# Sums of squares from rounded parts in a cross attention, and products of zeros at the head of a decoder kernel

**Trace summary.** How to read it: one execution, slowest core, us unless ns; L and a number is a source line. 1 busy time by engine, 2 the same in 40 slices (tenths; PEclk the granted TensorE clock), 3 DMA queues, 4 the chain that set the end, 5 groups by cost and what they waited for, 6 DMA issues and landing times.

```text
span 1465.4 us, 24334 instructions
## 1 busy us (share of the span) xinstructions
PE 1408.6 (96%) x7634; PEld 1177.6 (80%) x7634; DVE 1095.3 (75%) x2490; ACT 856.5 (58%) x2151; POOL 610.7 (42%) x639
## 2 busy tenths in 40 slices
PE   7999999999999989999999999989999999999997
PEld 6788888887788867787778778768888888888875
DVE  4797666687688977766776776767787788887885
ACT  4556555655223157656755755647677677677661
POOL 4555444434022137556655755434243242242221
PEclk9999999999999999999999999989999999999999
DMA  8011110112122241330321221310012012012000
GB/s 323 1 73 72 73 72 4 68 33 101 58 87 91 109 146 43 110 120 30 130 100 57 100 102 58 129 72 30 15 72 87 15 73 86 15 72 78 1 0 30
DMA packets 30134, 107.73 MB, mean 74 GB/s; under 512 B 3847, under 2 KB 13191, under 8 KB 22104
## 3 DMA queue, kind: packets, MB, share of 16 engines
q1 hardware_dynamic: 30040, 106.58, 19.9%
HBM read 97.07 MB, written 9.50 MB: 73 GB/s over the span
## 4 chain that ended last, share of the span: by engine, by line
PE 62%; DVE 15%; issue 10%; POOL 6%; ACT 4%; DMA 1%; POOLq 0%; SPq 0%; DVEq 0%; ACTq 0%
PE bank L186 11%; PE bank L187 11%; PE bank L188 11%; PE bank L1629 7%; PE bank L1796 3%; POOL yss L1429 2%; PE bank L316 2%; PE bank L1811 2%; PE bank L285 2%; PE bank L1817 2%; PE bank L339 2%; PE bank L1813 2%; PE bank L1754 1%; POOL tmp L159 1%; PE bank L1253 1%
## 5 line engine op out<-in xcount | busy, mean ns | idle before, releaser
L159 POOL TENSOR_TENSOR tmp<-tmp,sin 128x512 f32<-128x512 f32 x80 | 112.1, 1401 | 210.5 <-ACT tmp L152 210.5
L188 PE MATMUL bank<-wo_low,att_high 128*128 128x512 f32 x384 | 150.6, 392 | 0.0
L2108 DVE SCALAR_TENSOR_TENSOR logit<-bank,qss,amask 128x512 f32<-128x512 f32 x128 | 91.0, 747 | 60.1 <-PE bank L188 58.9
L2014 POOL TENSOR_TENSOR qss<-qss,half 128x4 f32<-128x4 f32 x32 | 34.8, 1090 | 200.5 <-DVE qss L2094 200.5
L1629 PE MATMUL bank<-kT,wg 128*128 128x256 f32 x512 | 112.9, 383 | 2.9 <-ACT prob L1663 2.9
L1915 ACT ACTIVATE prob<-logit,rmax 128x512 f32<-128x512 f32 x128 | 91.6, 719 | 38.6 <-DVE rmax L2112 38.6
L1629 PEld LDWEIGHTS bank<-kT,wg 128*128 128x128 f32 x512 | 98.0, 192 | 16.7 <-ACT prob L1663 3.3
L186 PE MATMUL bank<-l_wo_high,att_high 128*128 128x512 f32 x256 | 104.6, 409 | 1.8 <-DVE att_low L1513 1.1
L187 PE MATMUL bank<-xT_high,wq_low 128*128 128x512 f32 x256 | 103.0, 402 | 0.0
L187 PE MATMUL bank<-l_wo_high,att_low 128*128 128x512 f32 x256 | 99.8, 390 | 0.0
L1929 ACT ACTIVATE p_high<-bank 128x512 fp32r<-128x512 f32 x128 | 70.1, 597 | 47.2 <-PE bank L1796 46.8
(11 more groups left out here) (285 smaller groups left out, 4447.5 us busy)
## 6 DMA issues: line engine op xcount, KB each, us to landing
wq<-in_l_wq SPq DMA_DIRECT2D x16, 1024.0 KB, 5.8
wo<-in_l_wo SPq DMA_DIRECT2D x16, 1024.0 KB, 4.9
wkv<-in_l_wkv SPq DMA_DIRECT2D x16, 512.0 KB, 5.7
wg<-in_l_wg SPq DMA_DIRECT2D x8, 1024.0 KB, 4.8
wq<-in_x_wq SPq DMA_DIRECT2D x8, 1024.0 KB, 7.2
wo<-in_x_wo SPq DMA_DIRECT2D x8, 1024.0 KB, 4.9
kT<-in_x_wkv SPq DMA_DIRECT2D x8, 512.0 KB, 4.2
kv_keys<-logit SPq DMA_DIRECT2D x8, 512.0 KB, 4.6
```

What stands on the lines that cost most here:

```text
L159: eng.tensor_tensor(halves(tmp[4 + j % 2]), halves(tmp[2 + j % 2]), per_batch(sin), ALU.mult).then_inc(sem(f"{l}_sinp"), 1)
L188: return eng.matmul(dst, a_high, b_low, start=False, stop=stop)
L2108: dve.scalar_tensor_tensor(logit[s % 2][:, c, :], bank[3 + c][:, :], qss[p][:, 1, h, 2 * b + c:2 * b + c + 1], amask[:, c, :], ALU.mult, A ...
```

**Timings so far.**

| | before |
|---|---|
| median of 3 runs | 1465.16 us (1463.89 to 1466.05) |
| profiled execution, its own time | 1467.3 us |
| its span | 1465.4 us |
| TensorE busy | 1408.6 us (96% of the span) |
| VectorE busy | 1095.3 us (75%) |
| ScalarE busy | 856.5 us (58%) |
| GpSimd busy | 610.7 us (42%) |
| GpSimd, subtractions of low parts in the cross attention, and powers of the queries' sums (32) | 1.27 to 1.3 us, and 1.09 us, each |

**Computes.**

```python
def _rmsnorm(x, w):
    xf = x.astype(jnp.float32)
    var = jnp.mean(xf * xf, axis=-1, keepdims=True)
    return (xf * jax.lax.rsqrt(var + EPS)).astype(x.dtype) * w
q = (hidden_states @ Wq.T).reshape(bsz, q_len, H, HD).transpose(0, 2, 1, 3)
k = (cross_attention_states @ Wk.T).reshape(bsz, kv_len, KVH, HD).transpose(0, 2, 1, 3)
v = (cross_attention_states @ Wv.T).reshape(bsz, kv_len, KVH, HD).transpose(0, 2, 1, 3)
q = _rmsnorm(q, q_norm_w)
...
k = _rmsnorm(k, k_norm_w)
scale = 1.0 / np.sqrt(HD)
scores = jnp.einsum('bhqd,bhkd->bhqk', q, k) * scale
scores = scores + attention_mask[:, :, :, :kv_len]
probs = jax.nn.softmax(scores.astype(jnp.float32), axis=-1).astype(q.dtype)
out = jnp.einsum('bhqk,bhkd->bhqd', probs, v)
```

**Patch.** The squares of a head's queries are split as the other operands are: ScalarE copies them to a rounded part, GpSimd subtracts for the rest, and TensorE sums both against two rounded columns of ones, with two fp32r products for each of the four row tiles in place of one float32 product. VectorE reads every other column of the sums. At the head, VectorE sets a tile to zero and TensorE multiplies it ten times (128 x 128 by 256 columns, float32) ahead of the first value products; and the first keys' weights are split by ScalarE and VectorE in place of GpSimd. Some semaphores are joined under one name, with the counts they then have.

```diff
--- before.py
+++ after.py
@@ -268,6 +268,8 @@
 
             return (p, s // GH, s % GH) if s >= 0 else (1 - p, 1, STEPS + s - GH)
 
+        FILLERS = 10
+
         def l0_tensor(pe):
             def key(n, freed):
                 pe.wait_ge(sem("split"), l0_wk_ready(n))
@@ -397,9 +399,11 @@
                     out_split(pe, "l0", bank[L0_LATE[0]], 2, [3], w)
                     out_split(pe, "l0", bank[L0_LATE[1]], 3, [3], w)
 
+            pe.wait_ge(sem("filled"), 2)
+            for _ in range(FILLERS):
+                pe.matmul(bank[5][:, 0:L], tmp[6][:, 0:P], tmp[6][:, 0:L], start=True, stop=True)
             pe.wait_ge(sem("ld_xT"), 2 * 16)
             value(0, 0, (0, 1, 2, 3))
-            pe.wait_ge(sem("low_part"), KC)
             key(0, None)
             query(0, 0, 0, bank[0], None)
             query(0, 0, 1, bank[1], ("l0_cosp", 1))
@@ -491,6 +495,8 @@
             act.wait_ge(sem("ld_xT"), 2 * 16)
             for c in range(KC):
                 act.activation(l0_xT[0][c][:, :], xT[:, c, :], ACT.Copy).then_inc(sem("high_part"), 1)
+            act.wait_ge(sem("l0_wkv0"), 16)
+            act.activation(l0_wk[0][:, :, :], wkv[0][:, :, 0:HD], ACT.Copy).then_inc(sem("split"), 1)
             act.wait_ge(sem("l0_wq0"), 16)
             for c in range(KC):
                 act.activation(wq_high[0][:, c, :], wq[0][:, c, :], ACT.Copy).then_inc(sem("high_part"), 1)
@@ -539,7 +545,6 @@
                     rope_sin_part(pool, "l0", n, 3)
 
             pool.wait_ge(sem("ld_xT"), 2 * 16)
-            split_keys(0, 0)
             pool.wait_ge(sem("ld_const"), 6 * 16)
             for j in range(3):
                 rope_sin_part(pool, "l0", 0, j)
@@ -639,10 +644,14 @@
                         residual_add(dve, "l0", g, t, bank[L0_LATE[t - 2]])
                     ln_stats(dve, 0, 1, "l0_added", 4 * g)
 
+            dve.memset(tmp[6][:, 0:L], 0.0).then_inc(sem("filled"), 1)
             for c in range(KC):
                 dve.wait_ge(sem("high_part"), c + 1)
                 dve.tensor_tensor(l0_xT[1][c][:, :], xT[:, c, :], l0_xT[0][c][:, :].bitcast(F32), ALU.subtract)\
                    .then_inc(sem("low_part"), 1)
+            dve.wait_ge(sem("split"), 1)
+            dve.tensor_tensor(l0_wk[1][:, :, :], wkv[0][:, :, 0:HD], l0_wk[0][:, :, :].bitcast(F32), ALU.subtract)\
+               .then_inc(sem("split"), 1)
             for c in range(KC):
                 dve.wait_ge(sem("high_part"), KC + c + 1)
                 dve.tensor_tensor(wq_low[0][:, c, :], wq[0][:, c, :], wq_high[0][:, c, :].bitcast(F32),
@@ -683,7 +692,7 @@
 
         def ln_gpsimd(pool, n, k):
             pool.wait_ge(sem("ln_var"), 2 * n + k + 1)
-            pool.wait_ge(sem("half"), 1)
+            pool.wait_ge(sem("filled"), 2)
             pool.tensor_tensor(lnr[:, 1, 2 * k:2 * k + 2], lnr[:, 0, 2 * k:2 * k + 2], half[:, 0:2], ALU.pow)\
                 .then_inc(sem("ln_rstd"), 1)
 
@@ -1710,6 +1719,10 @@
         k_high = [over(f"k_high{i}", [P, B * C], f"kT{i}") for i in range(2)]
         k_low = [over("k_low0", [P, B * C], "klow0"), over("k_low1", [P, B * C], "wmix")]
 
+        sq_high = [over(f"sq_high{i}", [P, T], "identb", i * T * 4) for i in range(2)]
+        sq_low = [over(f"sq_low{i}", [P, T], f"tmp{2 + i}") for i in range(2)]
+        unit = over("unit", [P, 2], "win")
+
         def high_chunk(act, done, high, t, c):
             act.activation(high[:, c, :], t[:, c, :], ACT.Copy).then_inc(sem(done), 1)
 
@@ -1735,6 +1748,9 @@
         def x_step(p, s):
 
             return (p, s // GH, s % GH) if s >= 0 else (1 - p, 1, STEPS + s - GH)
+
+        def ffn_chunk(c):
+            return x_wo_chunk(NG - 1, KC - 1, True) + c + 1
 
         def x_tensor(pe):
             def query(m, p, h, freed):
@@ -1750,9 +1766,12 @@
 
             def query_sums(m, h):
                 pe.wait_ge(sem("x_qlow"), 4 * m + h + 1)
+                pe.wait_ge(sem("x_sqlow"), 4 * m + h + 1)
                 for t in range(NT):
-                    last = pe.matmul(bank[h % 2][:, t:t + 1], tmp[2 + h % 2][:, t * P:(t + 1) * P],
-                                     ones[:, 0:1], start=True, stop=True)
+                    rows_ = slice(t * P, (t + 1) * P)
+                    dst = bank[h % 2][:, 2 * t:2 * t + 2]
+                    pe.matmul(dst, sq_high[h % 2][:, rows_], unit[:, :], start=True, stop=False)
+                    last = pe.matmul(dst, sq_low[h % 2][:, rows_], unit[:, :], start=False, stop=True)
                 last.then_inc(sem("x_qss"), 1)
 
             def turn_keys(m, p, half_, turned):
@@ -1892,6 +1911,8 @@
                 if due(4 * m + h - 1):
                     act.wait_ge(sem("x_qss"), 4 * m + h - 1)
                 act.activation(tmp[2 + h % 2][:, :], bank[h % 2][:, :], ACT.Square).then_inc(sem("x_q"), 1)
+                act.wait_ge(sem("x_q"), 4 * m + h + 1)
+                act.activation(sq_high[h % 2][:, :], tmp[2 + h % 2][:, :], ACT.Copy).then_inc(sem("x_sqhigh"), 1)
 
             def high_values(m, p, half_):
                 if half_ == 0:
@@ -1971,9 +1992,9 @@
                     if s in (6, 7) and last_group:
                         act.wait_ge(sem("ld_ffn"), 16 * 5)
                         for c in (2 * s - 12, 2 * s - 11):
-                            high_chunk(act, "ffn_high", wq_high[0], wq[0], c)
+                            high_chunk(act, "x_high", wq_high[0], wq[0], c)
                         if s == 7:
-                            act.activation(lora_high[:, :, :], loraA[:, :, :], ACT.Copy).then_inc(sem("ffn_high"), 1)
+                            act.activation(lora_high[:, :, :], loraA[:, :, :], ACT.Copy).then_inc(sem("x_high"), 1)
                     if s < 2:
                         query(g, p, s + 2)
                     if s in (4, 5) and not last_group:
@@ -1989,6 +2010,7 @@
                     turned(7)
                     headed(7)
 
+            act.activation(unit[:, :], ones[:, 0:2], ACT.Copy)
             query(0, 0, 0)
             query(0, 0, 1)
             for half_ in range(2):
@@ -2009,7 +2031,14 @@
                 .then_inc(sem("x_krms"), 1)
 
         def x_gpsimd(pool):
+            def squares_rest(m, h):
+                pool.wait_ge(sem("x_sqhigh"), 4 * m + h + 1)
+                pool.tensor_tensor(sq_low[h % 2][:, :], tmp[2 + h % 2][:, :], sq_high[h % 2][:, :].bitcast(F32),
+                                   ALU.subtract).then_inc(sem("x_sqlow"), 1)
+
             def query_pow(m, p, h):
+                if h >= 2 or not (isinstance(m, int) and m == 0):
+                    squares_rest(m, h)
                 pool.wait_ge(sem("x_qmean"), 4 * m + h + 1)
                 pool.tensor_tensor(qss[p][:, 1, h, :], qss[p][:, 0, h, :], half[:, :], ALU.pow)\
                     .then_inc(sem("x_qrms"), 1)
@@ -2052,12 +2081,14 @@
                     query_weights(g + 2, p, (0, 1, 2, 3))
                 if last_group:
                     for c in range(KC):
-                        pool.wait_ge(sem("ffn_high"), c + 1)
-                        low_chunk(pool, "ffn_low", wq_high[0], wq_low[0], wq[0], c)
-                    pool.wait_ge(sem("ffn_high"), KC + 1)
+                        pool.wait_ge(sem("x_high"), ffn_chunk(c))
+                        low_chunk(pool, "x_split", wq_high[0], wq_low[0], wq[0], c)
+                    pool.wait_ge(sem("x_high"), ffn_chunk(KC))
                     pool.tensor_tensor(lora_low[:, :, :], loraA[:, :, :], lora_high[:, :, :].bitcast(F32),
-                                       ALU.subtract).then_inc(sem("ffn_low"), 1)
-
+                                       ALU.subtract).then_inc(sem("x_split"), 1)
+
+            for h in range(2):
+                squares_rest(0, h)
             query_pow(0, 0, 0)
             query_pow(0, 0, 1)
             low_values(0, 0)
@@ -2091,7 +2122,7 @@
             def query_mean(m, p, h):
 
                 dve.wait_ge(sem("x_qss"), 4 * m + h + 1)
-                dve.tensor_scalar(qss[p][:, 0, h, :], bank[h % 2][:, 0:NT], HD * 1e-5, None, ALU.add)\
+                dve.tensor_scalar(qss[p][:, 0, h, :], bank[h % 2][:, 0:2 * NT:2], HD * 1e-5, None, ALU.add)\
                    .then_inc(sem("x_qmean"), 1)
 
             def body(g, p, last_group):
@@ -2207,7 +2238,7 @@
         def ffn_tensor(pe):
             def low_rank(k):
                 pe.wait_ge(sem("low_part"), FFN_LOW + 2 * k + 2)
-                pe.wait_ge(sem("ffn_low"), KC + 1)
+                pe.wait_ge(sem("x_split"), ffn_chunk(KC))
                 cols = slice(k * L, (k + 1) * L)
                 for c in range(KC):
                     last = product(pe, bank[LOW_BANKS[k]][0:NR, 0:L], (lora_high[:, c, :], lora_low[:, c, :]),
@@ -2219,7 +2250,7 @@
                 pe.wait_ge(sem("ln_xT"), NT * 4 + t + 1)
                 for c in range(KC):
                     if t == 0:
-                        pe.wait_ge(sem("ffn_low"), c + 1)
+                        pe.wait_ge(sem("x_split"), ffn_chunk(c))
```

(6 more changed lines are left out.)

**Estimate beforehand.** TensorE was taken to bound the cross attention, busy 189.31 of 190 us. Head -2.6, start +1.2, step 5 waits +7.0 and sums -1.3 gave +4.3 us, so 1469 us, range 1459 to 1473.

**After the run.** The edit cost 0.65% of the run time.

The changed kernel took 1476.65 us (median of 5 runs, 1472.94 to 1477.69) beside 1465.16 us before (by now 5 runs, 1463.89 to 1469.21): ratio 1.0065, 95% interval 1.0047 to 1.0083, so slower, by 0.65% (the two medians alone are 11.5 us or 0.78% apart). The spans of the two profiled executions are 1474.8 and 1465.4 us; the 9.4 us between them are what the traces have to show.

The account below looks back on a forecast made before the run.

Parts of the forecast that it names:

- The wait in step 5: Cross attention, step 5 of a group: TensorE's sums wait 1.0 us for GpSimd's subtraction in seven groups, +7.0 us.
- The head of the kernel: Kernel's first microseconds: zeros bring value products to full speed, keys' weights are split sooner, queries' weights then limit, -2.6 us.
- The sums themselves: Cross attention, eight records a head: no saving, at most 0.08 us a head, 2.5 us over 32 heads; half entered, -1.3 us.
- The start of the cross attention: Start of that stage: ScalarE copy and GpSimd subtraction replace a 0.7 us wait for the low part, about +1.2 us.
- The rival that rounded weights load in half the time: Cross attention sums: 0.4 us less a head, 13 us in all, kernel at 1457 us; chance of faster 0.27.

**Why the prediction was wrong.**

The main cause of the slowdown is one place in GpSimd's queue. A group is eight steps over four heads. In step 5 of every group but the last, the new subtraction for the next group's first head stood behind three chunks of output weights, although its input was ready 1.4 us earlier (1133.46 against 1134.85 us). TensorE, which had no slack there, waited for it: it fell behind by about 1.2 us in each of six groups and 0.7 us in the first, 8.0 us of the 9.4 us between the two traces. With only that subtraction moved ahead of the third chunk the kernel took 1.0005 times the time of the kernel before (0.9988 to 1.0022), where the change took 1.0065 times (1.0047 to 1.0083); by the traces the move took 7.7 of the 8.0 us away.

The prediction named this wait and forecast slower, but its 1469 us, +4.3 us, was too little, and its upper bound of 1473 us was passed by the 1476.65 us measured. Its steps, against the traces:

- The wait in step 5, forecast at 1.0 us in seven groups, +7.0 us. Right in place and mechanism: 0.7 us once and 1.22 us six times, +8.0 us. The forecast missed the 0.08 us by which the eight records of the sums lengthen behind a wait (0.89 in place of 0.81 us), and took the subtraction at 1.27 us, where it took 1.33 us there.
- The head of the kernel, forecast at -2.6 us and carried to the end of the sum. This is the step that failed most. The zeros and the moved split together did win 2.42 us by the first logits (the weights of the queries, named as the next limit, held nothing up: TensorE ran without a wait from 11.64 us through the first queries), but 0.3 us were left when the cross attention began. Most of it, 1.63 us, went in the first group: behind a pause of TensorE, as long as before (3.50 and 3.49 us), the mean granted clock from 36 to 42 us was 0.72 in place of 1.00. The rest went by 974 us in the stages between, which the runs do not take apart; in three other profiled executions with the same head the lead at that place was 0.4, 0.0 and 1.1 us. With the head alone the kernel took 0.9987 times the time of before (0.9973 to 1.0001). An instruction that starts earlier at the head is not a span that ends earlier.
- The sums themselves, forecast at no saving or at most 0.08 us a head, entered with -1.3 us. Measured: nothing. Where nothing was awaited the eight records took 0.81 us before and after (in step 6 they took 0.08 us more and began 0.08 us sooner), and the slow first product behind them stayed (0.20 us to its successor in both). The argument, that weight loads set their time and their number is the same, fits these times; the half of the slow product that was put into the sum against it was not found. The Trainium skill, TensorE: Matmul & The Clock Gate, section LDWEIGHTS (loading the stationary operand), gives the time of a load in ns as its columns divided by 1.2, whatever the rows, so an estimated 107 ns for 128 columns. The trace agrees: 0.81 / 8 = 0.10 us for a record with one or two columns to stream.
- The start of the cross attention, forecast at +1.2 us. Measured +1.6 us, from 0.3 us ahead at its first q_low to 1.3 us behind at step 3 of its first group. TensorE waited 1.62 us for the second head's subtraction, where it had waited 0.24 us for the low part of the queries; the forecast had set a wait of 0.7 us against it, which the trace before does not show. The granted clock is no part of these 1.6 us, as its mean from 979 to 1007 us was 0.82 in both kernels.
- The rival that rounded weights load in half the time, for 1457 us: refuted, as the eight records still take 0.81 us.

Together: -0.3 + 1.6 + 8.0 + 0.0 = +9.3 us, the 9.4 us of the spans. The medians are 11.5 us apart; the 2 us more are in no trace, and five runs of the kernel before already spread over 5.3 us. The forecast's +4.3 us lacks 2.3 us of lost head, 1.3 us of sums, 1.0 us of waits and 0.4 us of start.

The copies on ScalarE, 32 of 0.63 us, cost nothing that can be measured: with them and without the subtraction (the rounded part summed twice) the kernel took 0.9992 times the time of before (0.9978 to 1.0006). No wait of TensorE for these copies shows in its trace either. GpSimd, at 42% of the span and far from being the busiest engine, had no room in the one place that counted. The Trainium skill, TensorE: Matmul & The Clock Gate, section Architectural detail: the array is 16× 32×32, not 1× 128×128, calls the queue of each of GpSimd's cores strictly first in, first out. The trace agrees, as the subtraction starts as the third chunk ends and not when its input is there.

What stays open: why the clock fell behind the pause in the changed kernel and not in the one before, which was profiled once. It was 0.50 to 0.73 from 36 to 42 us in all five executions with the moved split, and 0.73 in the one of them without the zeros, so these are not needed for it. How the 2.42 us divide between the zeros and the moved split stays open too: without the zeros 0.9 us were won in a single execution, in which TensorE came to its full speed at 11.3 us, and at 13.3 us in the kernel before.

**What to carry to other kernels.**

When work is added to an engine with much idle time, look up what stands ahead of it in that engine's queue at the moment the busiest engine wants its result; here 42% busy meant 1.2 us of wait a group, and moving one subtraction ahead of one chunk took it away. Count a gain at the head of a kernel only as far as the trace shows it carried past the next pauses. A record of one or two columns took 0.10 us here in either type, and a float32 product leaves two of them, so splitting it into two rounded products saved nothing.

**What the runs showed of the hardware that was not expected.**

Two pauses of TensorE of the same length, 3.49 and 3.50 us, were followed by granted clocks of 1.00 and of 0.72 from 36 to 42 us, in kernels whose attention work before the pause was the same but 2.4 us earlier in the second; the lead shrank by 1.6 us there. Each is one execution. And ten products of zeros, started at 1.19 us, did bring TensorE to its full speed before the first value products: the zeros themselves went from 0.427 to 0.216 us a record by 6.4 us, and the 32 value records behind them took 3.73 us, where they took 6.47 us in the kernel before. The profile's clock column read 1.00 in these microseconds in both kernels, at the lower speed and at the full one.
